# A mixture-of-experts stage that runs every token through every expert, and a norm whose root is a power on GpSimd

## The edit

L1's stage is now a stage of its own, `stage_moe_dense`. It works in 6 chunks of 342 tokens. In each chunk all 16 experts and the shared one multiply all 342 tokens; an expert's result is scaled by the token's weight for it (zero when it wasn't chosen, one for the shared expert) while VectorE adds it to a sum `ya`, and GpSimd adds that sum to `H` at the end of the chunk. No slots, indirect transfers, loads or stores are left in this stage. The norm, turning and routing of the next chunk are done in pieces between the experts of the present one. L0 and L2 keep `stage_moe`. In the last stage both roots go from ScalarE to GpSimd, as an addition and a power of -0.5, and VectorE's two reciprocals go.

```diff
+            def root(self, e, k, power, r=0):
+                e.wait_ge(self.var_ready, k + 1)
+                e.tensor_tensor(self.rstd[r][:, :], self.mv[r][:, :, 1], eps[0:TP, 0:self.n], ALU.add).then_inc(self.rstd_made, 1)
+                e.wait_ge(self.rstd_made, k + 1)
+                e.tensor_tensor(self.sd[r][:, :], self.rstd[r][:, :], power[:, 0:self.n], ALU.pow).then_inc(self.sd_ready, 1)
...
+        def stage_moe_dense(n_ffn, loads, NE, shared, NHB, kind):
...
+            POS = 2
...
+            def pieces(prep, k, r, nxt, x):
+
+                if nxt and x - POS + 1 in range(6):
+                    prep(k + 1, 1 - r, x - POS + 1)
...
+                @block.tensor
...
+                    def prep(k, r, part):
+                        if part in (1, 2):
+                            kb = part - 1
+                            if kb == 0:
+                                e.wait_ge(ln.xn_ready, k + 1)
+                                e.wait_ge(s_ready if relu else lg_ready, k + 1)
...
+                            for j in range(CT):
+                                m = e.transpose(misc[:, TP * j:TP * j + TP], ln.xn[0][:, j, kb * P:kb * P + P],
...
+                        if part == 3:
...
+                                    m = e.matmul(misc[0:TP, 16 * j:16 * j + NE], xT[r][:, kb, TP * j:TP * j + TP],
...
+                    def gate_up(k, r, x):
+                        for b in range(NHB):
+                            n = x * NHB + b
+                            slot = (r * NG_ + n) % 2
+                            e.wait_ge(h_made, k * NG_ + n + 1)
+                            for g in range(1 if relu else 2):
+                                w0 = n * P if relu else (2 * x + g) * P
+                                for kb in range(KB):
+                                    m = e.matmul(gu[slot][g][:, 0:CW], FW1[:, kb, w0:w0 + P], xT[r][:, kb, :],
+                                                 start=kb == 0, stop=kb == KB - 1)
+                            m.then_inc(gu_ready, 1)
+
+                    def down(k, r, x):
+                        if x < NX:
+                            e.wait_ge(h_made, 2 + k * NG_ + (x + 1) * NHB)
...
+                        for j in range(CT):
+                            y = py[j][:, 0:D]
+                            e.wait_ge(y_used, (k * NY + x) * CT + j + 1)
...
+                            for b in range(NHB):
+                                m = e.matmul(y, hb[(r * NX + x) % 2][b][:, TP * j:TP * j + TP], FW2[:, x * NHB + b, :],
+                                             start=b == 0, stop=b == NHB - 1)
+                            m.then_inc(y_ready, 1)
+
+                    def body(k, r, nxt):
+                        e.wait_ge(x_ready, KB * k + 2)
+                        for x in range(NX):
+                            pieces(prep, k, r, nxt, x)
+                            gate_up(k, r, x)
+                            if x:
+                                down(k, r, x - 1)
...
+                @block.vector
...
+                    def accumulate(k, r, x):
...
+                                m = e.scalar_tensor_tensor(out=ya[r][:, j, :], in0=y, scalar=C[r][:, j, x:x + 1],
+                                                           in1=ya[r][:, j, :], op0=ALU.mult, op1=ALU.add)
...
+                    def body(k, r, nxt):
+                        for x in range(NX):
+                            pieces(prep, k, r, nxt, x)
+                            if not relu:
...
+                                e.tensor_tensor(hb[(r * NX + x) % 2][0][:, :], sg[slot][:, :], gu[slot][1][:, 0:CW],
+                                                ALU.mult).then_inc(h_made, 1)
+                            if x:
+                                accumulate(k, r, x - 1)
...
         def stage_ternary(n_ffn, loads):
...
-                        e.reciprocal(frs[:, :], fsd[:, :]).then_inc(own, 1)
-                        e.wait_ge(own, OWN * t + 2)
...
-                        ln.vector(e, 2 * i + 2)
+                        ln.vector_scaled(e, 2 * i + 2)
...
-                    def root(t):
-                        e.wait_ge(v_ready, t + 1)
-                        e.activation(fsd[:, :], fmv[:, 1:2], ACT.Sqrt, bias=eps[0:TP, :]).then_inc(s_ready, 1)
...
+                @block.gpsimd
...
+                    def root(t):
+                        e.wait_ge(v_ready, t + 1)
+                        e.tensor_tensor(fve[:, :], fmv[:, 1:2], eps[0:TP, :], ALU.add).then_inc(e_ready, 1)
+                        e.wait_ge(e_ready, t + 1)
+                        e.tensor_tensor(frs[:, :], fve[:, :], power[:, :], ALU.pow).then_inc(s_ready, 1)
...
-        stage_moe(1, NL1, 16, 1, 1, "sigmoid")
+        stage_moe_dense(1, NL1, 16, 1, 1, "sigmoid")
```

More of the change, by code:

```diff
@@ L224, in vector_apply, with vector_scaled @@
                                         self.rstd[r][:, j:j + 1], ALU.subtract, ALU.mult)
+                i.then_inc(self.xn_ready, 1)
+            def root(self, e, k, power, r=0):
[3 more added lines that the diff above has]
+                e.tensor_tensor(self.sd[r][:, :], self.rstd[r][:, :], power[:, 0:self.n], ALU.pow).then_inc(self.sd_ready, 1)
+            def vector_scaled(self, e, k, r=0):
+                self.vector_stats(e, k)
+                e.wait_ge(self.sd_ready, k + 1)
+                e.wait_ge(self.tr_ready, self.signals * k + 1)
+                for j in range(self.n):
+                    i = e.tensor_scalar(self.xn[r][:, j, :], H[:, self.n * k + j, :], self.mv[r][:, j, 0:1],
+                                        self.sd[r][:, j:j + 1], ALU.subtract, ALU.mult)
                 i.then_inc(self.xn_ready, 1)
@@ L2050, in stage_moe, with chunks, _, prep @@
             st.close()
+        def stage_moe_dense(n_ffn, loads, NE, shared, NHB, kind):
+            st = Stage()
+            relu = kind == "relu"
+            NX = NE + shared
+            NG_ = NX * NHB
+            NY = NX + relu
+            topk = 4 if kind == "sigmoid" else 2
+            POS = 2
+            ln = Norm(st, CT, KB)
+            xT = [st.sb(f"xT{r}", [P, KB, CW]) for r in range(2)]
+            sg = [st.sb(f"sg{r}", [P, CW]) for r in range(2)]
+            hb = [[st.sb(f"h{r}_{n}", [P, CW]) for n in range(NHB)] for r in range(2)]
+            ya = [st.sb(f"ya{r}", [TP, CT, D]) for r in range(2)]
+            C = [st.sb(f"C{r}", [TP, CT, NX]) for r in range(2)]
+            lg = st.sb("lg", [TP, CT, NE])
+            pb = st.sb("pb", [TP, CT, NE])
+            sel = st.sb("sel", [TP, CT, NE])
+            eq = st.sb("eq", [TP, CT, NE])
+            big = st.sb("big", [TP, CT, NE])
+            c1 = st.sb("c1", [TP, CT])
+            c2 = st.sb("c2", [TP, CT])
+            top = st.sb("top", [TP, CT, 8])
+            tix = st.sb("tix", [TP, CT, 8], U32)
+            tif = st.sb("tif", [TP, CT, 8])
+            sT = [st.sb(f"sT{r}", [8, CW]) for r in range(2)] if relu else None
+            gu = [[st.psum(f"gu{r}_{n}", [P, 512]) for n in range(2)] for r in range(2)]
+            py = [st.psum(f"py{j}", [TP, 512]) for j in range(CT)]
+            misc = st.psum("misc", [P, 512])
+            x_ready = st.sem("x_ready")
+            r_ready = st.sem("r_ready")
+            lg_ready = st.sem("lg_ready")
+            ex_in = st.sem("ex_in")
+            ex_out = st.sem("ex_out")
+            c_ready = st.sem("c_ready")
+            ct_ready = st.sem("ct_ready")
+            s_ready = st.sem("s_ready")
+            gu_ready = st.sem("gu_ready")
+            sg_ready = st.sem("sg_ready")
+            h_made = st.sem("h_made")
+            y_ready = st.sem("y_ready")
+            y_used = st.sem("y_used")
+            h_added = st.sem("h_added")
+            own = st.sem("own")
+            c_set = st.sem("c_set")
+            def chunks(e, body, prologue):
+                prologue()
+                with e.Fori(0, NCH // 2 - 1) as i:
+                    body(2 * i, 0, True)
+                    body(2 * i + 1, 1, True)
+                body(NCH - 2, 0, True)
+                body(NCH - 1, 1, False)
+            def pieces(prep, k, r, nxt, x):
+                if nxt and x - POS + 1 in range(6):
+                    prep(k + 1, 1 - r, x - POS + 1)
+            with nc.Block() as block:
+                @block.tensor
+                def _(e):
+                    e.sem_inc(ln.tr_ready, 1)
+                    e.sem_inc(y_ready, 2 * CT)
+                    e.wait_ge(ffn_loaded[n_ffn], loads)
+                    def prep(k, r, part):
[4 more added lines that the diff above has]
+                                e.wait_ge(s_ready if relu else lg_ready, k + 1)
+                            else:
+                                e.wait_ge(x_ready, KB * k + 1)
+                            for j in range(CT):
+                                m = e.transpose(misc[:, TP * j:TP * j + TP], ln.xn[0][:, j, kb * P:kb * P + P],
+                                                ident[0:TP, 0:TP])
```

(221 more changed lines are left out.)

3 lines of the change are left out of this document (removed).

## The program it belongs to

```python
def _L1_ffn_ref(...):              # 16 experts, 4 chosen per token, one shared expert
    scores = sigmoid(xt @ gate_w.T)
    _, idx = top_k(scores + gate_b, 4)
    w = take(scores, idx); w = 2.5 * w / sum(w)
    comb = zeros((T, 16)).at[arange(T)[:, None], idx].add(w)
    for e in range(16):            # 256 -> 2 x 128 -> 256
        g, u = split(xt @ w13[e].T)
        y = y + comb[:, e, None] * ((silu(g) * u) @ w2[e].T)
    g, u = split(xt @ w13_s.T)
    return y + (silu(g) * u) @ w2_s.T

def _L3_ffn_ref(...):              # ternary weights, 256 -> 1024 -> 256
    h = gelu(x @ ternary(W_fc))
    h = (h - mean(h)) * rsqrt(var(h) + 1e-5) * ln_w + ln_b
    return h @ ternary(W_proj)
```

## Baseline

| what | value |
| --- | --- |
| median time, three runs | 3851.25 us (3847.36 to 3859.68) |
| time of the profiled execution | 3814.85 us |
| its span in the profile, granted TensorE clock | 3812.8 us, 0.80 |
| TensorE matmuls / weight loads busy | 2414.6 us (63%) / 1330.9 us (35%) |
| VectorE, ScalarE, GpSimd busy | 1828.6 us (48%), 1043.6 us (27%), 674.2 us (18%) |
| mixture stage of L1 in the trace | about 1800 to 2388 us, 588 us |
| last stage (L3) in the trace | about 3600 to 3797 us |

### Its profile

The page is one execution under the profiler, slowest core; times in us unless marked ns, Lnnn a source line. Parts: engine busy times, 40 slices in busy tenths (PEclk is TensorE's granted clock), DMA queues, the critical chain, the costliest instruction groups (busy, mean ns, idle before and its releaser), DMA issues. The chain is left out here.

```text
span 3812.8 us, 49846 instructions
## 1 busy us (share of the span) xinstructions
PE 2414.6 (63%) x12544; PEld 1330.9 (35%) x12545; DVE 1828.6 (48%) x4920; ACT 1043.6 (27%) x1924; POOL 674.2 (18%) x559
## 2 busy tenths in 40 slices
PE   5577768666265777776426650463497357778697
PEld 3233335444143233323314430342265223333354
DVE  2566645521245777775501113596322436666543
ACT  2244432211011333333101100112122123444375
POOL 0000000230402333332440017133400300000100
PEclk9799978788677678777658875686599678999898
DMA  7411230022256011011122223200111361111000
GB/s 227 98 45 47 52 129 0 32 72 72 69 151 137 23 34 34 26 30 34 40 73 67 72 67 80 89 0 18 53 55 55 93 160 31 41 44 33 11 0 22
DMA packets 191088, 230.36 MB, mean 60 GB/s; under 512 B 30358, under 2 KB 169286, under 8 KB 189958
## 3 DMA queue, kind: packets, MB, share of 16 engines
q1 hardware_dynamic: 163334, 195.37, 18.3%
q0 software_dynamic: 27648, 33.86, 3.3%
HBM read 127.10 MB, written 101.85 MB: 60 GB/s over the span
## 5 line engine op out<-in xcount | busy, mean ns | idle before, releaser
L1008 ACT ACTIVATE stage_E<-stage_S 128x513 f32<-128x513 f32 x800 | 469.7, 599 | 712.5 <-PE stage_S L844 367.1
L787 PE MATMUL stage_slot<-stage_KS,stage_QS 120*128 120x256 bf16 (+2 forms) x1280 | 423.5, 348 | 297.0 <-DMA stage_KS<-k_stacks 122.9
L919 DVE TENSOR_REDUCE stage_mx<-stage_slot 128x1 f32<-128x512 f32 (+2 forms) x768 | 362.7, 510 | 143.6 <-PE stage_slot L787 133.7
L787 PEld LDWEIGHTS stage_slot<-stage_KS,stage_QS 120*128 120x128 bf16 x1280 | 127.4, 103 | 623.3 <-DVE stage_mx L919 206.8
L844 PE MATMUL stage_S<-stage_QS,stage_KS 128*128 128x257 bf16 (+1 forms) x1536 | 325.5, 305 | 17.7 <-ACT stage_E L1008 13.6
L2023 POOL DMA_INDIRECT stage_XN<-y_slots,stage_pos x144 | 166.8, 1158 | 740.4 <-DMA y_slots<-stage_ys 697.4
L763 PE MATMUL stage_AV<-stage_E,stage_VG 128*32 128x257 f32 (+1 forms) x3072 | 284.2, 459 | 16.7 <-ACT stage_E L1008 13.4
L915 DVE CUSTOM_DVE_ANT_0 stage_scr<-stage_slot,stage_G 128x257 f32<-128x257 f32 (+1 forms) x512 | 205.8, 423 | 82.5 <-PE stage_slot L787 73.1
L1956 PE MATMUL stage_bk<-FW,stage_xT 128*128 x672 | 236.2, 502 | 11.2 <-issue 10.2
L283 PE MATMUL stage_tr<-ident,stage_ln_xn 114*128 114x114 f32 x144 | 32.9, 407 | 320.0 <-DVE stage_ln_xn L223 320.0
L1737 DVE COPY stage_ys<-stage_bk 128x512 f32<-128x512 f32 x84 | 58.1, 692 | 340.5 <-PE stage_bk L1983 340.5
(11 more groups left out here) (268 smaller groups left out, 3762.4 us busy)
## 6 DMA issues: line engine op xcount, KB each, us to landing
stage_xs<-x_slots SPq DMA_DIRECT2D x84, 256.0 KB, 2.7
y_slots<-stage_ys SPq DMA_DIRECT2D x84, 256.0 KB, 2.2
q_stacks<-stage_part SPq DMA_DIRECT2D x72, 256.5 KB, 5.6
k_stacks<-stage_part SPq DMA_DIRECT2D x72, 256.5 KB, 6.7
stage_QS<-q_stacks SPq DMA_DIRECT2D x48, 384.8 KB, 4.1
stage_KS<-k_stacks SPq DMA_DIRECT2D x48, 384.8 KB, 5.1
stage_VG<-v_rows SPq DMA_DIRECT2D x48, 256.0 KB
v_rows<-stage_vs SPq DMA_DIRECT2D x48, 228.0 KB
```

The costliest lines, as they stand in the source:

```text
L787: e.matmul(ps[0:qn, 0:hw], QS[r1][0:RP, j, q0:q0 + qn], KS[r1][0:RP, j, h0:h0 + hw], start=True, stop=True).then_inc(slot_ready, 1)
L919: e.tensor_reduce(mx[0:qn, i, j, h:h + 1], ps[0:qn, 0:hw], AX.X, ALU.max)\
L1008: e.activation(E[(r * NC + c) % 2 * GH + j][0:cn, :], S2[(r * N2 + s) % 2][0:cn, W0:W0 + T], ACT.Exp, scale=HD ** -0.5).then_inc(e_ready, 1)
```

## On the chip

The edit saved 5.0% of the run time.

The changed kernel takes 3661.76 us (median; 3660.42 to 3665.81) against 3855.47 us before. The ratio is 0.9498 (95% interval 0.9473 to 0.9524), 194 us less. The profiled execution took 3659.8 us of span. The traced execution of before happened to be 1% under its kernel's median, so the two spans differ by only 153 us. Taken from the last instruction of the stage ahead to its own last one, the mixture stage of L1 went from 582 to 413 us (the 588 us read from stretches of 20 us are a little too many), 169 us less, and the last stage gave 16; stages that the diff doesn't touch took 32 us longer in the trace after, about half ahead of the mixture stage and half between the two.

The account below looks back on a forecast made before the run. TensorE was to set the dense stage's pace (461 us, 127 less) and was already 94% busy in the last stage (8 us back). The sum was 3851 - 127 - 8 = 3716 us, range 3665 to 3780.

Parts of the forecast that it names:

- the sum: Whole kernel: 3851 us less 127 for the dense stage and 8 for the last stage, 3716 us.
- the allowances around the matmuls: Dense stage: 40 us for TensorE waiting, 30 for first preparation and last addition, 15 for a dipping clock.
- Matmuls: Dense stage: 4,272 columns at 0.86 ns, 3.7 us per expert and chunk, 376 us in all.
- the forecast's row: Profile row of the last stage at clock 1.00: 41 matmuls averaging about 265 columns took 9.39 us, 0.86 ns per column.
- Stalls: Dense stage: next chunk's routing and norm on VectorE between experts hold TensorE up 8 us per chunk, 40 us.
- Start and end: Dense stage: the first chunk's preparation and the last addition add 30 us.
- The clock: Dense stage: a dipping clock adds 15 us.
- the last stage's term: Last stage: 36 table loads, 46 us of ScalarE, go, but only 8 us come back.
- the bound: Last stage: TensorE is already busy 94%, so at most 6% of some 150 us comes back, 8 us.
- The loads: Last stage: 36 table loads of 1.28 us go, 46 us of ScalarE.
- The rival's price: Dense stage at a low clock: 6.7 us per expert and chunk, 682 us in all, kernel about 4010 us.
- The forecast's way to end slower: Dense stage: the clock stays low, kernel about 4010 us; given little, with slower overall at 0.04.

## Review

### Why the prediction missed its range from above

The kernel went from 3855 to 3662 us. The forecast was 3716 us with a range of 3665 to 3780, so the direction and the mechanism were right and the gain, 194 us, came out larger than the 139 that 3716 leaves (the sum itself took off 135 from the first median, 3851.25). The miss lies in the size of the terms.

**The main cause of the outcome.** The dispatched mixture stage took 588 us by its stretches (582 by its instructions), and in some 200 of them TensorE had no work: GpSimd issued 72 scatters and then 72 gathers, one after another, 1.12 us each with 0.3 us between, and experts could neither start before the last scatter nor hand on results before the last store. With only these 144 transfers left out of the old stage the kernel took 171 us less; with only the dense stage put in, 176 us less (ratio 0.9547, 0.9509 to 0.9585); the stage itself came to 415 us in the one and to 413 us in the kernel after. So the saving is the transfers and the waits they make. That all tokens then go through all 17 experts costs little against the sorted pairs: 102 rounds of an expert and a chunk on an engine busy 347 of 360 us at clock 1.00, against 307 us of pairs on an engine busy 205 us at 0.85, which also had to turn rows in and out. The prediction named the transfers, the idle TensorE and the pace of the dense stage, and these hold.

**The step that failed: the allowances around the matmuls.** The forecast gave the dense stage 461 us: 376 of matmuls, 40 of stalls, 30 for the start and the end, 15 for a dipping clock. It took 413:

- Matmuls: 102 rounds of 3.60 us, 367 us. Nine experts instead of seventeen took 170.7 us off, 3.56 us a round, which confirms that TensorE sets the pace. The forecast's 0.86 ns per column came from an average of 265 columns per matmul instruction; a tile of the last stage has 34 instructions with 9,332 columns, 274 on average, and with these the forecast's row (41 instructions, 9.39 us busy) gives 0.83. The dense stage's 3.60 us for 4,272 columns is 0.84. The Trainium skill ("FP8 and Floating Point Precision", section TensorE Precision Notes) says that true FP32 makes 4 passes through the array; an estimate from that page, 2,136 columns of float32 matmul times 4 at 2.4 GHz, is 3.56 us, and the trace agrees.
- Stalls: forecast 8 us per chunk, 40 in all. TensorE's waits after the first expert's start add up to about 16 us (13.3 - 8.6 for the norm, 10.8 and 0.6 for sums and hidden values); turning and routing, which the sum had left out, push the rounds apart by another 2 us in each of five chunks, 10 us. The choice keeps VectorE for 5.8 us, but while it runs TensorE goes on with the gate and up matmuls of two experts and the down matmuls of one, whose inputs are ready. With the choice left out the stage fell by only 11.5 us.
- Start and end: 13 us before the first expert and 3 us after the last, against 30.
- The clock: 0.50 until 1830 us, while the first chunk is prepared, 0.63 as the mean of the next 5 us, in which the first two experts start (16 matmuls in 6.25 us instead of some 4.8, 1.5 us lost), then 1.00 to the last matmul, against an allowance of 15 us. Stalls of 2 us did not lower it.

13 + 367 + 10 + 16 + 1.5 + 3 is about 411, the measured 413 within what the stretches resolve. All four terms erred the same way: together 48 of the missing 55 us, and the last stage's term some 8 more.

This is where the choice stands in the trace of the changed kernel (timeline; the brackets give the idle time before and its releaser). TensorE starts the gate and up matmuls of an expert at 1923.76; its next matmuls come at 1927.97, 1.75 us after those have drained, when VectorE has finished choosing (last choice instruction at 1926.90) and has written the hidden values and freed an output bank:

```profile
1921.26 0.19 DVE L2277 COPY stage_lg<-stage_misc 114x48 f32<-114x48 f32 x1
...
1923.76 2.47 PE L2174 MATMUL stage_gu<-stage_xT,FW 128*128 128x342 f32 x8
...
1926.90 0.20 DVE L2322 TENSOR_SCALAR stage_C<-stage_sel 114x48 f32<-114x48 f32 x1
1927.03 0.50 DVE L2354 TENSOR_TENSOR stage_h<-stage_sg,stage_gu 128x342 f32<-128x342 f32 x1
1927.44 1.26 DVE L2342 SCALAR_TENSOR_TENSOR stage_ya<-stage_py,stage_C,stage_ya 114x256 f32<-114x256 f32 x3
1927.97 1.14 PEld L2191 LDWEIGHTS stage_py<-FW,stage_h 128*114 128x114 f32 x6 [2.29 <-DVE stage_ya L2342]
1927.97 1.55 PE L2191 MATMUL stage_py<-FW,stage_h 128*114 128x256 f32 x6 [1.75 <-DVE stage_ya L2342]
```

**The last stage: forecast 8 us, measured 15.7 in the trace and 16.7 as a kernel of its own (ratio 0.9963, 0.9943 to 0.9983, which is 6 to 22 us).** The step that failed is the bound "TensorE is already busy 94% there, so at most 6% comes back". In the traces the first matmuls of two tiles in a row start 8.70 us apart before and 7.87 us after, 9.5% less, and the 18 additions that end the tiles were spread over 145.7 us (3648.6 to 3794.3) before and over 132.4 us after, 9%. TensorE's idle time, 0.60 us per tile before, is less than what it loses by waiting, because the profile counts a matmul as busy beyond the moment at which the next one can start: in the dense stage each of eight gate and up matmuls lasts 0.45 us, though the group behind them starts 2.31 us after the first. So 94% busy was not 94% of the peak. Columns would have told: the 9,332 columns of a tile take 7.86 us at the dense stage's 0.84 ns, which is the pace after, and 8.70 us is 90% of that pace. (The count of instructions in 10 us does not tell, for their widths differ: 41 in the row before, 40 in the faster one after.)

The loads were named rightly as what goes, but not where they stood. Before, ScalarE copies the turned features, loads the table of Gelu and applies Gelu to the hidden values, which TensorE has had ready since 3695.15 us; VectorE's statistics wait for that, then its norm of a later tile, and TensorE's next turning waits for this norm:

```profile
3691.55 3.60 PE L2234 MATMUL stage_pf<-FW,stage_xT 128*114 128x512 f32 x8
...
3695.75 0.42 PE L2226 MATMUL stage_px<-ident,stage_ln_xn 114*128 114x114 f32 x2 [0.60 <-DVE stage_ln_xn L223]
...
3696.20 0.36 ACT L2172 ACTIVATE stage_xT<-stage_px 128x228 f32<-128x228 f32 x1 [1.15 <-PE stage_px L2226]
3696.58 1.28 ACT L2178 ACT_TABLE_LOAD   x1
3697.87 1.02 ACT L2178 ACTIVATE stage_g<-stage_pf 114x1024 f32<-114x1024 f32 x1
3698.91 1.28 ACT L2182 ACT_TABLE_LOAD   x1
3698.93 1.29 DVE L2126 BATCH_NORM_STATS2 stage_fst<-stage_g 114x6 f32<-114x512 f32 x2 [3.24 <-ACT stage_g L2178]
...
3700.25 3.60 PE L2234 MATMUL stage_pf<-FW,stage_xT 128*114 128x512 f32 x8
```

After, Gelu follows the copy at once, and TensorE no longer waits at this place:

```profile
3555.60 3.60 PE L2568 MATMUL stage_pf<-FW,stage_xT 128*114 128x512 f32 x8
...
3559.04 0.36 PE L2560 MATMUL stage_px<-ident,stage_ln_xn 114*128 114x114 f32 x2
...
3559.43 0.36 ACT L2493 ACTIVATE stage_xT<-stage_px 128x228 f32<-128x228 f32 x1 [1.21 <-PE stage_px L2560]
3559.69 1.02 ACT L2499 ACTIVATE stage_g<-stage_pf 114x1024 f32<-114x1024 f32 x1
...
3563.47 3.60 PE L2568 MATMUL stage_pf<-FW,stage_xT 128*114 128x512 f32 x8
```

Only the load ahead of Gelu, 23 of the 46 us, stands in this chain; the other one runs beside VectorE's statistics. With the roots on GpSimd but all 36 table loads kept by a root that nobody reads, the stage took 190.6 us, as long as the 189.1 before: the gain is the loads. The roots themselves did not become quicker: VectorE's waits for them are 23.6 us in the trace before and 35.2 after. The Trainium skill ("ScalarE: Activation LUTs", section What ACT_TABLE_LOAD costs) gives 1283 ns for a load, as the trace has it, and a drain of about 1380 ns more for every switch. The trace shows no such drain: in the dense stage the instruction ahead of a load ends at 1906.02 us, the load runs from 1906.04 to 1907.32 and the next activation starts at 1907.33. The measurement decides, and a load costs its 1.28 us here.

```profile
1905.72 0.30 ACT L248 ACTIVATE stage_ln_sd<-stage_ln_mv,eps 114x3 f32<-114x3 f32 x1 [0.82 <-DVE stage_ln_mv L214]
1906.04 1.28 ACT L2243 ACT_TABLE_LOAD   x1
...
1907.33 0.46 ACT L2243 ACTIVATE stage_sg<-stage_gu 128x342 f32<-128x342 f32 x1
```

**The rival's price.** The forecast's way to end slower was a clock that stays low. Its 682 us for the dense stage was worked out from 511 and 434 ns per matmul, durations that overlap. The same reading of the trace after, 8 x 453 + 6 x 380 ns, would give 5.9 us for a round that takes 3.60. The rival did not come about because the clock stayed at 1.00, as the last stage had shown for the same kinds of matmul.

What stays open: no run had the dense stage at the low clock, so what it would take there was not measured. And the kernel with the table loads kept took 11.6 us more than the one with the dense stage alone, of which its last stage explains 1.6; the rest arises in stages that are the same in both, and no run shows why.

### What to carry to other kernels

When a sorted, dispatched stage is compared with a dense one, price the phases in which the matrix engine stands still (here some 200 of 588 us) and the dense pace at full clock (columns times cycles per column); the stage with several times the matmul columns can be the shorter. Before adding an allowance for a busy helper engine, count how much work the main engine has ready in front of it: only what exceeds that is a stall, here 2 us of 5.8. Judge how near the matrix engine is to its peak by the time between two starts of the same matmul, against its columns times the time per column, rather than by its busy share or by a count of instructions.

### What the runs showed of the hardware

GpSimd takes 0.55 us for a power on 114 x 1 values and 0.19 us for the addition before it, and VectorE waits up to 1.0 us for each root made in this way, longer on average than it had waited for ScalarE's (35.2 against 23.6 us for 36 roots); what the way over GpSimd spares is ScalarE's change of tables, 1.28 us each time. A float32 matmul is two instructions in these traces, and its columns pass at 0.84 ns per column and instruction at clock 1.00 (3.60 us for 4,272). An indirect transfer of 114 rows takes GpSimd 1.12 us, with 0.30 us to the next one. TensorE kept its clock at 1.00 over 360 us of nearly unbroken float32 matmuls, stalls of about 2 us in every chunk included.
